# Two-layer sequence kernel, one core: the end of a turn's attention is issued inside the next turn, and the unread products go

## What was changed

A new function, `across_turns`, cuts the list at the last step of the last unit (`av` of unit 7, key block 3) into a head and a tail. The loop's body becomes: the next turn's `xt`, then the tail of the turn before, key by key between the first projections of the new turn, then the rest of the head. PE, ACT and POOL walk this list; DVE keeps its own cut of the loop and takes the same list from there. Turn 0 is written out without its tail, and the tail of turn 15 is written out behind the loop. All `idle` keys are removed. The copy `O_T`, which lay in the same buffer as the transposed x, moves to `r5`. Bank numbers and semaphore counts are those of before.

```diff
@@ sequence_order
-            o.append(("idle", "xt", 2))
@@
-    o.extend([("av", NU - 1, TT - 1, 0), ("av", NU - 1, TT - 1, 1), ("ot", NU - 1), ("idle", "ot", 1), ("tr", NU - 1)])
-    o.append(("idle", "dv", 1))
+    o.extend([("av", NU - 1, TT - 1, 0), ("av", NU - 1, TT - 1, 1), ("ot", NU - 1), ("tr", NU - 1)])
     o.extend(("at", 1, k) for k in range(KD))
-    o.append(("idle", "at", 1))
@@
+TAIL = ("av", NU - 1, TT - 1, 0)
+
+def across_turns(order):
+    cut = order.index(TAIL)
+    head, tail = list(order[:cut]), list(order[cut:])
...
+    new(("xt", 0, 0), ("xt", 0, 1))
+    old(("av", last, TT - 1, 0), ("av", last, TT - 1, 1), ("ot", last), ("dv", last))
+    new(("q", 0, 0))
+    old(("tr", last))
+    new(("k", 0, 0))
+    old(("at", 1, 0), ("at", 1, 1))
+    new(("g", 0, 0))
+    old(("wo", TT), ("nb", 3, TT - 1))
+    new(("init",), ("v", 0, 0))
+    old(("wo", TT + 1), ("nb", 3, TT))
+    new(("q", 0, 1))
+    old(("wo", TT + 2), ("nb", 3, TT + 1))
+    new(("k", 0, 1))
+    old(("wo", TT + 3))
+    assert not tail, tail
+    return o + [(0, key) for key in head]
@@
-        O_T = r_b[:, 0:HALF]
...
+        O_T = r5[:, 0:HALF]
@@ PE, and likewise ACT and POOL
-            turn(Turn(0, "first"))
+            turn(Turn(0, "first"), first)
             with pe.Fori(1, NB) as i:
-                turn(Turn(i, "loop"))
-            turn(Turn(NB, "last"))
+                for b, keys in runs(i, across):
+                    turn(b, keys)
+            turn(Turn(NB - 1, "loop"), tail)
+            turn(Turn(NB, "last"), orders["last"])
@@ PE
-                    elif k == "idle":
-
-                        for _ in range(key[2]):
-                            mm(bank[3], ident[:], w_f2[:, 0:2, :].rearrange("p a n -> p (a n)"), start=True, stop=True)
```

More of the change, by code:

```diff
@@ L1 @@
 from contextlib import ExitStack
+from itertools import groupby
 from typing import NamedTuple
@@ L233, with new, old @@
 WEIGHT = {"h0": 0.52, "h": 0.52, "w20": 0.82, "w2p": 0.82, "w2": 0.82}
+TAIL = ("av", NU - 1, TT - 1, 0)
+def across_turns(order):
+    cut = order.index(TAIL)
+    head, tail = list(order[:cut]), list(order[cut:])
+    o = []
+    def new(*keys):
+        for key in keys:
+            head.remove(key)
+            o.append((0, key))
+    def old(*keys):
+        for key in keys:
+            tail.remove(key)
+            o.append((-1, key))
+    last = NU - 1
+    new(("xt", 0, 0), ("xt", 0, 1))
[14 more added lines that the diff above has]
+    return o + [(0, key) for key in head]
 class Turn(NamedTuple):
@@ L324, in program, with runs @@
     plans, uses, uses_pre, uses_late = plan_banks(orders)
+    across = across_turns(order)
+    first = [key for key in orders["first"] if key in order[:order.index(TAIL)]]
+    tail = order[order.index(TAIL):]
+    def runs(i, entries):
+        for shift, run in groupby(entries, lambda entry: entry[0]):
+            yield Turn(i if shift == 0 else i - 1, "loop"), [key for _, key in run]
     ctx = ExitStack()
@@ L692, in _, with turn @@
                     g.sem_inc(filled[x], n)
-            def turn(b):
-                for key in orders[b.part]:
+            def turn(b, keys):
+                for key in keys:
                     k = key[0]
@@ L1157, in turn, with until @@
                                         ALU.subtract, ALU.mult).then_inc(S["ln_done"], 1)
[L1159 to L1165, removed]
+            def until(entries):
+                i = entries.index((0, ("dv", NU - 2))) + 1
+                return entries[:i], entries[i:]
+            begin, rest = until(across)
+            rest = [key for _, key in rest]
+            turn(Turn(0, "first"), first[:first.index(("dv", NU - 2)) + 1])
             with dve.Fori(1, NB) as i:
-                turn(Turn(i - 1, "loop"), tail)
-                turn(Turn(i, "loop"), head)
+                turn(Turn(i - 1, "loop"), rest)
+                for b, keys in runs(i, begin):
+                    turn(b, keys)
+            turn(Turn(NB - 1, "loop"), rest)
             turn(Turn(NB - 1, "loop"), tail)
```

## What the kernel has to compute

```python
# block 1, linear attention: 8 heads of 64
q = phi(x @ W_Q.T); k = phi(x @ W_K.T); v = x @ W_V.T      # phi = elu + 1
S = g * S + outer(k_t, v_t); z = g * z + k_t               # a scan over t
y = (S^T q_t) / (z . q_t + EPS) * sigmoid(x @ W_g.T + b_g)
x = layernorm(x + y @ W_O.T)
# block 2, feed-forward with the preceding row mixed in
x = layernorm(x + sigmoid(xr @ W_r.T) * (relu(xk @ W_k.T) ** 2 @ W_v.T))
# block 3, softmax attention: 16 query heads of 16, 4 key heads
attn = softmax(q k^T / 4); out = attn @ v
x = layernorm(x + out @ Wo + bo)
# block 4, feed-forward
h = x @ W1 + b1
x = layernorm(x + relu(h + coef * sin(theta + 0.1 * h)) @ W2 + b2)
```

## Where the time went without the edit

| what | before |
|---|---|
| time, median of 3 runs | 6991.78 us (6985.73 to 6992.32) |
| profiled execution | 6994.8 us, span 6993.1 us |
| PE (TensorE) busy | 6472.8 us, 93% of the span |
| DVE (VectorE) busy | 4884.8 us, 70% |
| ACT (ScalarE) busy | 3678.2 us, 53% |
| POOL (GpSimd) busy | 1219.2 us, 17% |
| granted TensorE clock, mean | 0.983 of full speed |
| chain that ended last | PE 55%, issue 21%, DVE 12%, POOL 7% |

### One profiled run, no edit

The page is one execution under the profiler, slowest core; times in us unless marked ns, Lnnn a source line. Parts: engine busy times, 40 slices in busy tenths (PEclk is TensorE's granted clock), DMA queues, the critical chain, the costliest instruction groups (busy, mean ns, idle before and its releaser), DMA issues.

```text
span 6993.1 us, 119693 instructions
## 1 busy us (share of the span) xinstructions
PE 6472.8 (93%) x35616; PEld 3555.5 (51%) x35616; DVE 4884.8 (70%) x9803; ACT 3678.2 (53%) x4903; POOL 1219.2 (17%) x1826
## 2 busy tenths in 40 slices
PE   6899999999999999999999999999999999999998
PEld 5355373553736536364363644636446374553734
DVE  4867668576685766857678586785867758677585
ACT  3453735537455474544646446464464645647455
POOL 1013021130211203012030120302203022130212
PEclk9899999999999999999999999999999999999999
DMA  1302011020110201102011020110301103011020
GB/s 46 50 8 43 17 31 30 8 46 18 31 26 8 46 18 31 26 8 51 13 31 26 8 51 13 31 26 8 56 8 31 26 8 56 8 31 29 16 44 7
DMA packets 144384, 187.36 MB, mean 27 GB/s; under 512 B 32736, under 2 KB 76768, under 8 KB 143712
## 3 DMA queue, kind: packets, MB, share of 16 engines
q1 hardware_dynamic: 143712, 179.00, 13.8%
HBM read 124.38 MB, written 50.33 MB: 25 GB/s over the span
## 4 chain that ended last, share of the span: by engine, by line
PE 55%; issue 21%; DVE 12%; POOL 7%; ACT 2%; DVEq 1%; SPq 1%; DMA 0%; POOLq 0%; ACTq 0%
PE banks L1179 15%; PE bank L1393 10%; PE bank L1361 9%; DVE neg L1090 5%; PE banks L1381 5%; PE banks L1425 4%; PE bank L1179 3%; PE bank L1292 3%; DVE neg L1082 2%; POOL r L739 2%; PE banks L1190 2%; PE bank L1290 1%; ACT r L859 1%; POOL ln_s L722 1%; PE bank L1190 1%
## 5 line engine op out<-in xcount | busy, mean ns | idle before, releaser
L859 ACT ACTIVATE r<-banks 128x1024 f32<-128x1024 f32 x2048 | 2002.4, 1024 | 560.4 <-PE banks L1381 558.6
L1090 DVE TENSOR_REDUCE neg<-bank 128x1 f32<-128x512 f32 x2560 | 1646.7, 685 | 471.6 <-PE bank L1361 468.1
L1393 PE MATMUL bank<-r,v_aug 128*32 128x512 f32 x8192 | 1108.3, 615 | 10.1 <-ACT r L859 10.1
L1082 DVE TENSOR_REDUCE neg<-bank 128x1 f32<-128x1024 f32 x768 | 919.4, 1219 | 147.9 <-PE bank L1361 141.0
L720 POOL TENSOR_TENSOR ln_s<-ln_s,cols 128x1 f32<-128x1 f32 x512 | 131.1, 256 | 3821.5 <-DVE ln_s L956 3821.5
L1425 PE MATMUL banks<-w_f,r 128*128 128x256 f32 x2048 | 566.3, 403 | 24.2 <-DVE r L1137 16.0
L1412 PE MATMUL banks<-r_a,w_f 128*128 128x512 f32 x1024 | 539.4, 636 | 33.7 <-DVE r L1137 33.3
L1425 PEld LDWEIGHTS banks<-w_f,r 128*128 128x128 f32 x2048 | 351.4, 189 | 180.1 <-issue 99.8
L739 POOL TENSOR_TENSOR r<-r 128x512 f32<-128x512 f32 x256 | 326.1, 1274 | 517.7 <-DVE r L1128 517.1
L714 POOL TENSOR_TENSOR r<-r 128x256 f32<-128x256 f32 x256 | 198.0, 773 | 1131.3 <-DVE r L1027 1131.3
L814 ACT ACTIVATE r<-banks 128x512 f32<-128x512 f32 x128 | 76.1, 595 | 502.3 <-PE banks L1190 502.3
(11 more groups left out here) (171 smaller groups left out, 11502.9 us busy)
## 6 DMA issues: line engine op xcount, KB each, us to landing
q_scratch<-q_parts SPq DMA_DIRECT2D x64, 512.0 KB, 4.3
q_first<-q_scratch SPq DMA_DIRECT2D x192, 128.0 KB, 4.5
q_second<-q_scratch SPq DMA_DIRECT2D x192, 128.0 KB, 6.1
q_own<-q_scratch SPq DMA_DIRECT2D x192, 128.0 KB, 7.8
q_late<-q_scratch SPq DMA_DIRECT2D x192, 128.0 KB, 6.3
xs<-x SPq DMA_DIRECT2D x64, 256.0 KB, 2.8
out<-xf SPq DMA_DIRECT2D x32, 512.0 KB, 3.0
w_f<-W SPq DMA_DIRECT2D x2, 1024.0 KB, 9.2
```

Source lines behind the costliest of these rows:

```text
L859: a(probs[:, 4 * (c % 2) + h, :], ps03[:, lo:lo + 2, :].rearrange("p a n -> p (a n)"), ACT.Exp, scale=1.0 / HD ** 0.5).then_inc(S["p"], 1)
L1082: last = v.tensor_reduce(neg[:, u % 2, n:n + 1], ps47[:, lo:lo + 2, :].rearrange("p a n -> p (a n)"), AX.X, ALU.max, negate=True).then_inc ...
L1090: v.tensor_reduce(neg2[:, n, r:r + 1], src, AX.X, ALU.max, negate=True).then_inc(S["mx"], 1)
L1393: last = mm(bank[7][32 * h:32 * h + 32, :], v_aug[:, TT * r + c, u % KV, :], probs[:, 4 * (c % 2) + h, r * HALF:(r + 1) * HALF], start=(c ...
```

## Timing with the edit

The kernel now needs 0.52% less time.

| | before | after |
|---|---|---|
| time, median of 5 runs | 6992.32 us (6985.73 to 6998.05) | 6952.89 us (6944.85 to 6965.07) |
| ratio | | 0.9948, 95% interval 0.9937 to 0.9960 |
| profiled execution | 6994.8 us, span 6993.1 us | 6951.81 us, span 6950.1 us |
| granted TensorE clock, mean | 0.983 | 0.980 |

A forecast was written before the change was run, and what follows sets the result against it. The prediction took the turn's end to be a chain carried by TensorE, from the last attention products to the first projection. Saving 5.2 us in each of 15 turns, 78 us, gave 6914 us, range 6898 to 6938 us.

The forecast's parts named there:

- The term of 5.2 us a turn: At the turn's end, turns 1 to 15: covering TensorE's waits saves 5.2 us a turn, 78 us in all.
- 5.5 us: Saving per turn if all waits are covered: 4.9 us of unread products plus 0.6 us waiting for the exponentials.
- cautious end: Saving of perhaps 4.5 us a turn, if a new wait of some tenths shows at the transposes or low part.
- The clock term: Behind the loop's jump: the granted clock stays at 1.00 without the unread products, so no loss was counted.
- unlikely case: Clock falls to 1.2 GHz after the jump, 11.5 us of projections at half rate: about 7080 us; slower given 0.03.
- 4.9 us a turn: Four groups of unread products between last attention products and first projection, without overlap with neighbours, counted as saved.

## Looking back

### Why the prediction was right about the side and wrong about the size

**The main cause of the 39 us.** At the turn's end TensorE waited for the copy, the division, two more copies and the low part of x, and unread products stood in these waits. The new order puts real projections there, so that nothing has to be filled. The last score products of a turn and the transposes of the next input's second half lie 60.27 us apart instead of 64.77 us: 4.5 us less per turn at full clock, 65 us in 15 turns by the shortest turns (4.3 us). It takes both halves of the change. With the unread products removed and the order left alone the kernel took 7025.6 us, with the order changed and the products kept 7008.3 us, and the kernel before took 6994.3 us beside both.

**The term of 5.2 us a turn.** The forecast had a turn lose 5.5 us if all waits are covered and 4.5 us if a new wait of some tenths shows, and summed with 5.2. The mechanism held, and the size was near the cautious end, 4.3 us. Three things came off the 5.5 us. The jump's pause was 2.26 us in the turn read and not 2.07. Some 0.3 us are lost before the first output projection, whose input is copied late. Some 0.6 us are lost where VectorE stands in a layer norm for GpSimd; with those norms put behind VectorE's next two steps the stretch was 0.73 us shorter. That makes 0.9 us off the 5.2 us, 13 us in 15 turns.

**The clock term, put at nothing.** The forecast held that the granted clock would not fall behind the loop's jump, because the jump's pause stood there before without a fall and the attention keeps TensorE nearly full. This step failed. It rested on one turn's windows. Over all turns, the kernel before had the fall at 4 of its 15 turn starts, and the changed kernel has it at 12. Most falls cost about 1.6 us (transposes and attention products take 4.5 us instead of 2.87), and three of the 12 last twice as long and cost 2.8 to 2.9 us. That is far from the 11.5 us a turn that the forecast gave to its unlikely case, so a fall in nearly every turn still left the kernel faster.

The whole adds up in the two profiled executions. The 15 stretches from last score products to the second half of x take 977.1 us before and 927.6 after. At their shortest length they would be 67 us less (15 times 4.3, and 2 us more for the first, which has no jump). What lies above the shortest length grew from 9.1 to 26.6 us, 17.5 us more; the time at the lower clock in these stretches grew from 13.7 to 51.2 us, and half of that growth, an estimate of what it costs, is 18.8 us. The rest of the program took 6.5 us more, 5.0 of them in the attention's stretch, where the clock was not lower for longer (153.6 us before, 150.2 after); that part stays open. 67 less 17.5 less 6.5 is 43 us, and the spans differ by 43.0 us.

**Why the clock falls there.** The change moved the loop's jump from behind the output projections to right behind the attention's products. A pause of 2.26 us now follows work in which TensorE already stops for 0.2 to 0.4 us every few products (busy 12.48 of the last 13.5 us, against 8.56 of 8.70 us ahead of the pause before). The rival was that the clock fell because the unread products were gone; putting two of them back behind the jump left 11 falls of 15, and all five 12. With TensorE's jump put among the third projections, and all else in place, the turn starts had no fall in 15, and the new place had 3 in 13 jumps. The kernel took 6943.8 us, with a mean clock of 0.983 to 0.986 in its runs against 0.978 to 0.981. The length of the pause does not explain this: of the pauses over 2.4 us long, 2 of 7 had a fall at the new place, and 37 of 39 in the five kernels that jump behind the attention's products. That it is the thin work ahead of the pause that counts, and not what follows it, is the likelier reading and not shown apart.

The two levels seen, 1.00 and 0.50, are those of the Trainium skill, page "TensorE: Matmul & The Clock Gate", section "What's actually happening", by which the clock follows how busy the array has been of late. The trace agrees with that direction: 12 falls behind 14 jumps where thin work stands ahead, 3 behind 13 where dense work does. In the page's section "HAM oscillation — how this bites in real kernels" it is waits for DMA that bring the clock down; here the pause is the loop's jump.

**The price of the unread products.** The forecast counted their 4.9 us a turn as saved. In the old order they were worth 31 us: they held the clock up through the waits they filled. Without them 14 of 15 turns had a fall at the turn's end or start, and in the turn read the output projections took 5.73 us instead of 3.72. This was no error in the sum, since the new order removes the waits as well, but it is why the halves can't be had singly.

### What to carry to other kernels

An independent piece of the next turn laid over a chain of short dependent steps gains what the waits were worth, provided that the fillers go at the same time; either half alone may lose. Look at where the loop's jump lands when its body is cut anew: here a pause of 2.1 to 2.6 us between dense products mostly cost its own time alone (3 falls behind 13 jumps), but behind the attention's thin ones it took the clock with it (12 behind 14). Before taking a stretch's clock as safe, look at that stretch in every turn and not in one.

### What the runs showed of the hardware that was not expected

- The loop's jump stops TensorE's sequencer for 3.3 to 4.0 us in every turn of every kernel, at whichever place the loop is cut. The branch itself, from the changed kernel's records of the loop's line:

```profile
L1479 PEldq COMPARE_BRANCH  x15: 83/3530/3866, 861.2 to 6863.0; - x15
```

  Its median is 3530 ns, and its least, where the loop is left and the code goes straight on, 83 ns. TensorE is idle for only a part of that, as products issued before it still run (in the turn read the branch is on record from 3436.18 to 3439.51 and TensorE works until 3437.52). It was idle 2.20 to 2.80 us in the changed kernel, 1.83 to 2.39 us in the kernel before. With the unread products alone removed it was idle 0.99 us in a turn whose output projections ran mostly at half clock. The Trainium skill, page "Runtime: NRT & Kernel Launch", section "Instruction fetch mechanics", says that a taken branch whose target is not in the window already fetched stalls until the target's page is fetched. The two numbers agree with that; that the time is the fetch was not tried.
- At equal order of work the clock does not fall in every turn: 12 of 15, 9 of 15, 13 of 15 in kernels that differ only later in the turn. The length of the jump's pause, which varies from turn to turn, has a share. Over the five kernels with the jump behind the attention's products, 37 of 39 pauses longer than 2.4 us had a fall, and 20 of 31 shorter ones. What else decides about a single turn was left open.
